# The last pass of a graph network: first half moved into the second convolution's turns

### What is the reference?

```python
h = jnp.maximum(_layernorm(x, axis=-1), 0.0)              # x: 100000 x 64, 25000 edges
x = x + _L0_gnn_ref(h, edge_weight, edge_index, ...)       # four-layer MLP on summed neighbours
h = jnp.maximum(_layernorm(x, axis=-1), 0.0)
x = x + _L1_gnn_ref(h, edge_index, edge_attr_2, ...)       # two convolutions:

def _cgconv(x, edge_index, edge_attr, Wf, bf, Ws, bs, gamma, beta):
    src, dst = (edge_index[0], edge_index[1])
    z = jnp.concatenate([x[dst], x[src], edge_attr], axis=-1)
    m = jax.nn.sigmoid(z @ Wf + bf) * jax.nn.softplus(z @ Ws + bs)
    agg = jax.ops.segment_sum(m, dst, num_segments=x.shape[0])
    mu = jnp.mean(agg, axis=0)
    var = jnp.var(agg, axis=0)
    agg = (agg - mu) * jax.lax.rsqrt(var + BN_EPS) * gamma + beta
    return agg + x
h = jax.nn.relu(_cgconv(x, ...))
out = jax.nn.relu(_cgconv(h, ...))
```

### What was edited?

The table is cut into 49 units of 16 columns. In the turns of the second convolution, SyncE loads a unit of x1 and of the first aggregate. VectorE centres x1, scales the aggregate, and after ScalarE's squares makes the standard deviation and scales with a ReLU. TensorE sums offset row, aggregate and layer norm, ScalarE takes the ReLU, and SyncE stores the unit in y_tab, which is free by then. The last pass loads x1, that result and the second aggregate, each into four buffers; it no longer uses GpSimd and ScalarE. In both convolutions the scatter follows one group behind instead of two, the four key rows of a group are compared in one instruction out of one bank, and the attributes' transpose moves to another bank.

```diff
-                        if past(n, 2):
-                            c_scatter(n - 2, b, k)
+                        if past(n, 1):
+                            c_scatter(n - 1, 1 - b, k)
...
-                    for k in range(GT):
-                        t = GT * c + k
-                        dve.wait_ge(S["c_r"], t + 1)
-                        wait(dve, S["c_v"], t + 1 - 2 * GT)
-                        v.tensor_scalar(out=same[:, k // 2, k % 2, b * P:(b + 1) * P], in0=psum[k % 2][0:P, 0:P],
-                                        scalar1=e_key[:, b, 0, k:k + 1], scalar2=None, op0=ALU.is_equal)\
-                            .then_inc(S["c_same"], 1)
+                    dve.wait_ge(S["c_r"], c + 1)
+                    wait(dve, S["c_v"], GT * (c - 1))
+                    v.tensor_tensor(out=same[:, :, :, b * P:(b + 1) * P].rearrange("p a k j -> p (a k) j"),
+                                    in0=psum[0][0:P, 0:GT * P].rearrange("p (k j) -> p k j", j=P),
+                                    in1=e_key[:, b, 0, :].unsqueeze(2).to_broadcast([P, GT, P]), op=ALU.is_equal)\
+                        .then_inc(S["c_same"], 1)
...
+                def r_front(m, b):
...
+                    dve.wait_ge(S[f"r_x{b}"], (m - b) * 8 + 16 + extra)
...
+                    r_step(v.tensor_reduce(out=f_stat[:, 0, 0:UC], in_=cols(r_x[b]), axis=AX.X, op=ALU.add))
...
+                    v.tensor_tensor(out=cols(r_x[b]), in0=cols(r_x[b]), in1=b8(f_stat[:, 0, 0:UC]),
+                                    op=ALU.subtract).then_inc(S["r_xc"], 1)
...
+                    v.tensor_tensor(out=cols(r_a[b]), in0=cols(r_a[b]),
+                                    in1=bn_s[:, 0, 0, :].unsqueeze(1).to_broadcast([128, UC, D]),
+                                    op=ALU.mult).then_inc(S["r_p"], 1)
+                    dve.wait_ge(S["r_sq"], m + 1)
+                    v.tensor_reduce(out=f_stat[:, 2, 0:UC], in_=cols(r_sq), axis=AX.X, op=ALU.add)\
+                        .then_inc(S["r_ss"], 1)
...
+                    newton(r_step, f_stat[:, 3, 0:UC], f_stat[:, 4, 0:UC], f_stat[:, 5, 0:UC])
+                    v.scalar_tensor_tensor(out=cols(r_x[b]), in0=cols(r_x[b]), scalar=0.0,
+                                           in1=b8(f_stat[:, 4, 0:UC]), op0=ALU.max, op1=ALU.mult)\
+                        .then_inc(S["r_h"], 1)
+
+                def c_back_and_unit(n, b, c_back=c_back):
+                    c_back(n, b)
...
+                        r_front(n, b)
...
                     if past(n, 1):
                         c_results(n - 1, 1 - b)
+                    if i and past(n, 2):
+                        r_results(n - 2, b)
+                    if i and past(n, 1) and (not isinstance(n, int) or n - 1 < NU):
+                        r_squares(n - 1, 1 - b)
...
+                def r_sums(m, b):
...
+                    for q in range(2):
+                        bank, part = psum[1 + 2 * q], slice(q * W, (q + 1) * W)
+                        wait(pe, S["r_out"], 2 * (m - 1) + q + 1 if past(m, 1) else 0)
+                        t_.matmul(bank[:, :], ones3[:, :], t_row[:, 0].rearrange("p c d -> p (c d)"),
+                                  start=True, stop=False)
+                        t_.matmul(bank[:, :], ident[:, :], r_a[b][:, part], start=False, stop=False)
+                        t_.matmul(bank[:, :], ident[:, :], r_x[b][:, part], start=False, stop=True)\
+                            .then_inc(S["r_sum"], 1)
+
+                def c_back_and_unit(n, b, c_back=c_back):
+                    c_back(n, b)
+                    if past(n, 1):
+                        r_sums(n - 1, 1 - b)
...
+            for m in range(NB):
+                dve.wait_ge(S[f"f_in{m % 4}"], 48 * (m // 4 + 1) + (48 if m == NB - 1 else 0))
+                v.tensor_tensor(out=cols(l_a2[m % 4]), in0=cols(l_a2[m % 4]),
+                                in1=bn_s[:, 1, 0, :].unsqueeze(1).to_broadcast([128, BLK, D]),
+                                op=ALU.mult).then_inc(S["f_p"], 1)
+                if m:
+                    f_result(m - 1)
+            f_result(NB - 1)
...
+                    t_.matmul(bank[:, :], ones3[:, :], t_row[:, 1].rearrange("p c d -> p (c d)"),
+                              start=True, stop=False)
+                    t_.matmul(bank[:, :], ident[:, :], l_r[m % 4][:, part], start=False, stop=False)
+                    pe.wait_ge(S["f_p"], m + 1)
+                    t_.matmul(bank[:, :], ident[:, :], l_a2[m % 4][:, part], start=False, stop=True)\
                         .then_inc(S["f_sum"], 1)
```

More of the change, by code:

```diff
@@ L48 @@
 AHEAD = 25
+UC = 16
+UW = UC * D
+NU = (NCOL + UC - 1) // UC
 KA, KB = 112, P - 112
@@ L126, in __call__, with by_pairs @@
         self.eng.wait_ge(self.sem, self.start + self.count)
-def by_pairs(eng, total, body, ahead=1):
-    body(0, 0)
-    body(1, 1)
+def by_pairs(eng, total, body, ahead=1, first=2):
+    for g in range(first):
+        body(g, g % 2)
     end = 2 * ((total - ahead) // 2)
-    with eng.Fori(1, end // 2) as h:
+    with eng.Fori(first // 2, end // 2) as h:
         body(2 * h, 0)
@@ L147, in body @@
             back(g - 1, 1 - parity)
-    by_pairs(eng, total, body)
+    by_pairs(eng, total, body, first=4)
     back(total - 1, (total - 1) % 2)
@@ L231, in gnn_kernel @@
         at[0] = 0
-        for name in ("l_x1", "l_keep", "l_a1", "l_a2", "l_xc", "l_sq"):
-            carve(name, 1 if name == "l_sq" else 2, BLK * D)
+        for name in ("l_x1", "l_r", "l_a2"):
+            carve(name, 4, BLK * D)
         assert max(at[0], at_m) <= EG * W
@@ L236, in gnn_kernel @@
         y_in, z_sq, z_nrm, h_t = (views[k] for k in ("y_in", "z_sq", "z_nrm", "h_t"))
-        l_x1, l_keep, l_a1, l_a2, l_xc, l_sq = (
-            views[k] for k in ("l_x1", "l_keep", "l_a1", "l_a2", "l_xc", "l_sq"))
+        l_x1, l_r, l_a2 = (views[k] for k in ("l_x1", "l_r", "l_a2"))
         h_keep = area
@@ L246, in gnn_kernel @@
         pre_z = wide[:, :]
-        relu2 = pre_ht
+        r_x = [blk[0][:, k * UW:(k + 1) * UW] for k in range(2)]
+        r_a = [blk[1][:, k * UW:(k + 1) * UW] for k in range(2)]
+        r_sq, r_o = wide[:, 0:UW], wide[:, UW:2 * UW]
         m_stat = sb("m_stat", [128, 2, 4, Q * GC])
@@ L291, in block_parts, with unit_parts @@
                     (tab[MAIN:MAIN + lanes, :], tile[0:lanes, w:w + D])]
+        def unit_parts(tab, tile, m):
+            if not isinstance(m, int) or m < NU - 1:
+                return [(main(tab)[:, bass.ds(m * UW, UW)], tile)]
+            w = (LASTC - 1) * D
+            return [(main(tab)[:, m * UW:m * UW + w], tile[:, 0:w]), (tab[MAIN:MAIN + PN, :], tile[:, w:w + D])]
         def load_block(eng, tile, tab, m, done):
@@ L406, in _ @@
                         sp.wait_ge(S["d_sq"], n - i - 3)
+                    if i == 1 and m < 2:
+                        sp.wait_ge(S["r_sum"], 2 * NU)
                     load_block(sp, d_slot[m % 4], agg_tab[i], m, S[f"d_in{m % 4}"])
[L410 to L420, removed]
@@ L437, in _, with load_unit @@
-            store_out(NB - 1)
+                if i == 0:
+                    def load_unit(m):
+                        for name, tab, tiles in (("r_x", x1_tab, r_x), ("r_a", agg_tab[0], r_a)):
+                            for there, here in unit_parts(tab, tiles[m % 2], m):
+                                sp.dma_start(here, there).then_inc(S[f"{name}{m % 2}"], 16)
+                    sp.wait_ge(S["bn_done"], 1)
+                    load_unit(0)
+                    load_unit(1)
+                    for m in range(NU):
+                        if m + 2 < NU:
+                            sp.wait_ge(S["r_sum"], 2 * (m + 1))
+                            load_unit(m + 2)
+                        sp.wait_ge(S["r_out"], 2 * (m + 1))
+                        for there, here in unit_parts(y_tab, r_o, m):
+                            sp.dma_start(there, here).then_inc(S["r_stored"], 16)
@@ new lines, in load_last @@
+            def load_last(m):
+                if m >= 4:
+                    sp.wait_ge(S["f_out"], Q * (m - 3))
+                for tab, tiles in ((x1_tab, l_x1), (y_tab, l_r), (agg_tab[1], l_a2)):
+                    load_block(sp, tiles[m % 4], tab, m, S[f"f_in{m % 4}"])
+            sp.wait_ge(S["r_stored"], landed(NU - 1, 0) + 16)
+            for m in range(4):
+                load_last(m)
+            for m in range(NB):
+                sp.wait_ge(S["f_out"], Q * (m + 1))
+                store_block(sp, out, blk[m % 2], m, S[f"f_stored{m % 2}"])
+                if m + 4 < NB:
+                    load_last(m + 4)
@@ L592, in _ @@
                 by_pairs(pool, EG, c_group)
-                for n in (EG - 2, EG - 1):
-                    for k in range(GT):
[L595 to L620, removed]
+                for k in range(GT):
+                    c_scatter(EG - 1, (EG - 1) % 2, k)
         def newton(step, var, y, t):
@@ L798, in _, with offset_row, f_result @@
             step.phase()
```

(129 more changed lines are left out.)

66 lines of the change are left out of this document (9 added, 57 removed).

### What did one profiled run look like?

One profiled execution on the slowest core, in us unless ns is written; L12 is line 12 of the kernel. 1 busy time (PEld: TensorE's weight loads), 2 busy tenths in 40 slices (PEclk: granted clock), 3 DMA queues, 4 the chain that ended last, 5 costly groups with the idle time before them and its releaser, 6 DMA issues.

```text
span 5783.4 us, 54340 instructions
## 1 busy us (share of the span) xinstructions
PE 3053.1 (53%) x13700; PEld 2147.5 (37%) x13700; DVE 2889.9 (50%) x5953; ACT 1659.3 (29%) x3124; POOL 3727.1 (64%) x3287
## 2 busy tenths in 40 slices
PE   6863333433343888887444444436444444265556
PEld 4642222222222666665333333325333333242122
DVE  8964444444442666665444444423222222159998
ACT  4521111111112555554323323313222222122222
POOL 8877777777764333332888888845888888625554
PEclk8765555555556888898555555556555555577778
DMA  5521111111113333332111111123111111164443
GB/s 170 193 53 14 14 14 14 14 14 14 14 14 92 144 144 144 144 144 95 20 18 19 18 19 19 18 71 130 19 19 19 19 19 19 13 256 166 164 174 129
DMA packets 442855, 404.15 MB, mean 70 GB/s; under 512 B 388380, under 2 KB 388880, under 8 KB 408944
## 3 DMA queue, kind: packets, MB, share of 16 engines
q1 hardware_dynamic: 51528, 335.42, 15.4%
q0 software_dynamic: 390400, 67.21, 11.9%
q10 hardware_dynamic: 808, 0.17, 0.0%
HBM read 244.29 MB, written 155.27 MB: 69 GB/s over the span
## 4 chain that ended last, share of the span: by engine, by line
issue 24%; POOL 17%; PE 13%; DVE 9%; DMA 4%; ACT 1%; POOLq 0%; DVEq 0%; SPq 0%; ACTq 0%
POOL e_buf L466 11%; PE bank L1217 5%; POOL agg_tab L472 4%; DMA agg_tab<-v_buf,s_idx 3%; PE bank L1209 2%; DVE area L774 2%; DVE m_stat L767 2%; PE bank L1215 1%; PE bank L1362 1%; PE bank L1385 1%; PE bank L1387 1%; PE bank L1389 1%; DVE f_stat L629 1%; DVE f_stat L625 1%; DVE f_stat L628 1%
## 5 line engine op out<-in xcount | busy, mean ns | idle before, releaser
L1196 PE MATMUL bank<-ident,e_key 125*125 125x125 f32 x1600 | 434.7, 431 | 1538.1 <-DVE same L726 773.3
L487 POOL DMA_INDIRECT y_tab<-v_buf,to_i x400 | 794.6, 1987 | 366.4 <-issue 282.3
L1196 PEld LDWEIGHTS bank<-ident,e_key 125*125 125x125 f32 x1600 | 359.8, 318 | 1585.3 <-DVE same L726 801.7
L472 POOL DMA_INDIRECT agg_tab<-v_buf,s_idx x400 | 805.6, 2014 | 215.0 <-issue 133.3
L466 POOL DMA_INDIRECT e_buf<-agg_tab,g_idx x400 | 491.5, 1229 | 189.9 <-issue 121.0
L481 POOL DMA_INDIRECT area<-in_x,end_i x400 | 532.9, 1332 | 123.7 <-issue 121.6
L466 POOL DMA_INDIRECT e_buf<-x_tab,g_idx x400 | 498.7, 1247 | 132.6 <-issue 119.5
L767 DVE TENSOR_REDUCE m_stat<-area 128x8 f32<-128x512 f32 x400 | 272.0, 681 | 354.1 <-ACT area L1068 347.7
L519 POOL TENSOR_SCALAR m_stat<-m_stat 128x32 f32<-128x32 f32 (+1 forms) x400 | 92.9, 232 | 551.4 <-DVE m_stat L767 490.4
L1209 PE MATMUL bank<-ident,area 128*128 128x128 f32 x2000 | 322.5, 313 | 223.3 <-DVE area L774 219.5
L988 ACT ACTIVATE v_buf<-bank 125x128 f32<-125x128 f32 (+2 forms) x400 | 151.4, 380 | 873.4 <-DMA y_tab<-v_buf,to_i 793.7
(11 more groups left out here) (189 smaller groups left out, 7721.0 us busy)
## 6 DMA issues: line engine op xcount, KB each, us to landing
agg_tab<-wide SPq DMA_DIRECT2D x52, 992.0 KB, 12.1
area<-agg_tab SPq DMA_DIRECT2D x48, 1024.0 KB, 6.7
y_tab<-wide SPq DMA_DIRECT2D x24, 1024.0 KB, 4.5
area<-y_tab SPq DMA_DIRECT2D x24, 1024.0 KB, 5.0
area<-in_x SPq DMA_DIRECT2D x24, 1024.0 KB, 8.2
x_tab<-area SPq DMA_DIRECT2D x24, 1024.0 KB, 4.3
blk<-agg_tab SPq DMA_DIRECT2D x24, 1024.0 KB, 7.3
area<-x_tab SPq DMA_DIRECT2D x24, 1024.0 KB, 5.2
```

The costliest lines, as they stand in the source:

```text
L472: g.indirect_dma_start(out=tab[:, :], out_offset=bass.IndirectOffsetOnAxis(ap=s_idx[:, b, e, k:k + 1], axis=0), in_=vals[:, b, k, e, :], i ...
L487: g.indirect_dma_start(out=y_tab[:, :], out_offset=bass.IndirectOffsetOnAxis(ap=to_i[:, e, t:t + 1], axis=0), in_=vals[:, t // GT % 2, t % ...
L1196: return t_.matmul(bank[0:P, at_c:at_c + P], e_key[:, b, e, k:k + 1].to_broadcast([P, P]), idp, start=True, stop=True)
```

### How fast was the old version?

| what | before |
|---|---|
| time, median of 3 runs | 5791.78 us |
| the profiled execution: time, span | 5785.21 us, 5783.4 us |
| TensorE (PE) busy | 3053.1 us, 53% |
| VectorE (DVE) busy | 2889.9 us, 50% |
| ScalarE (ACT) busy | 1659.3 us, 29% |
| GpSimd (POOL) busy | 3727.1 us, 64% |
| granted TensorE clock, mean | 0.63 of full speed |
| data moved by DMA | 404.15 MB, mean 70 GB/s |

### What did the forecast say?

It took VectorE to pace the last pass, and GpSimd's gathers and scatters the second convolution's turns. 5792 - 335 (last pass) - 35 (drains) + 170 (longer turns) gave about 5590 us, 8 times in 10 between 5450 and 5720.

### Did it help?

New time over old: 0.9475, so faster.

The kernel after takes 5489.82 us (median of four runs, 5480.77 to 5493.67) against 5792.1 us: a ratio of 0.9475, 95% interval 0.9458 to 0.9491. It is 302 us faster. The profiled execution after took 5480.77 us with a span of 5479.0 us.

A forecast was written before the change was run, and what follows sets the result against it.

The forecast's parts named there:

- The last pass falls by 335 us, to 12 us a block: Last pass: 12 us a block for mixed reads and writes, 25 blocks about 300 us instead of about 635.
- The drains give 35 us: End of each convolution: scatters one group earlier, four fewer in the drain, saving 15 to 20 us twice, 35 in all.
- A new loop lengthens the second convolution's turns to 25 us and gives 170 us back: Second convolution: unit arithmetic chained across TensorE, ScalarE and VectorE lengthens turns from 21.5 us, 3.5 us over 50 turns.
- Loads may delay the chained scatters: Second convolution: loads of 1.5 MB a turn may delay the chained scatters; no separate size given.
- slow case: Loop at half clock, scatters behind loads: turns 30 us (425 us lost), last pass 14 us a block, about 5840 us.

The follow-up runs named there:

- the narrow arithmetic: Kernel after with the units' arithmetic cut to one column and no Newton steps, here also with their transfers from one partition only: 5379.0 us in one run.

### Why was the prediction right in its direction and off in two sizes?

The main cause of the measured 302 us is the last pass, which fell from 636.8 to 240.1 us. VectorE, busy about 24 us a block, set its pace; now a block starts every 9.2 us, with the DMA engines busy without a gap at 426 GB/s. Two things made the difference, and one run takes them apart. With GpSimd's elementwise work merely moved to VectorE in the kernel before, the centring behind the result of the block before, the last pass took 535.8 us and the kernel 5693.72 us, so doing without GpSimd alone is worth 101 us there. (With the centring earlier in the block VectorE waited 125 us for TensorE, and the kernel took 5819.98 us, as long as before within 0.5%.) The other 296 us are, by difference, the arithmetic that left the pass, together with the new form (four buffers, results straight from the sums) that this allowed.

What VectorE's 94% meant, the prediction did not see: it took it all for work. Its forecast of the pass did not hang on this, as it priced the new pass by the new work. With GpSimd's three operations cut to one column, and every VectorE instruction kept, the last pass of the kernel before took 379.5 us, 10.3 us a block less. Of these, 8.5 us were small steps: a step of 0.19 us that started inside a GpSimd operation ended with it, 3.5 to 4.4 us later. The Trainium skill, on its page "SBUF — State Buffer", section "Who interferes with whom", has VectorE share one of its two pairs of ports with GpSimd: a VectorE operation with two inputs in SBUF contends with a GpSimd operation that reads SBUF, one in a mode that uses both pairs of ports contends too, whichever was issued first blocks the other for the whole instruction, and a reduction does not contend. The trace agrees: with and without GpSimd's work the step with two inputs took 689 and 192 ns on average, the reduction 2276 and 2279 ns. The step on integers, of a kind that the section lists among those that can enter such a mode, took 1999 and 183 ns.

The steps of the prediction, one by one:

- **The last pass falls by 335 us, to 12 us a block.** Mis-sized: it fell by 397 us. The 12 us came from the 421 GB/s of a stretch of loads, marked down for reads and writes together. No mark-down was needed: the mix ran at 426 GB/s, 9.8 us a block. TensorE, forecast at 11 to 12 us a block or less at the full clock, had a granted clock of 0.99 in the pass and did a block in 8.9 us; that was the pace up to 5334 us, while there were blocks loaded ahead, and the transfers were the pace from there.
- **The drains give 35 us.** Near: from the last turn's start to the end of the statistics the first convolution took 136.5 us instead of 158.5 and the second 135.6 instead of 157.9, 44 us in all. Slightly longer turns of the first convolution, which the prediction did not price, took 9 us of it back (49 turns in 1044.2 us instead of 1035.4).
- **A new loop lengthens the second convolution's turns to 25 us and gives 170 us back.** Mis-sized, and only in part the wait that was forecast: the turns took 23.5 us, a mean over all that was 21.0 us before, which gives back 120 us. That the units' arithmetic is the larger part of this, and not their transfers, is shown by four corners: 21.5 us a turn with neither, 22.1 with the transfers alone, 23.55 with the arithmetic alone, 23.5 with both. The loop is real: with the transfers cut away the chain of waits runs over TensorE, VectorE and ScalarE alone, in rounds of 21.6 to 25.9 us. Its time was put at 27 us at half clock, less with a faster TensorE; the mean granted clock rose from 0.50 to 0.66 there. In the kernel after itself, though, the chain runs over GpSimd and the landing of its scatters and gathers and not over TensorE and VectorE, so the loop is a second limit of nearly the same length.
- **Loads may delay the chained scatters.** They do, and the prediction put no price of its own on it: landing scatters are 25.5% of the chain of the kernel after from 4000 to 4900 us. By themselves the transfers cost 0.6 us a turn. Taking them away beside the arithmetic did not shorten the turns, as the loop takes their place; the kernel took 5462.79 us so, 27 us less, of which the profiled runs place 10.8 us in the second convolution's drain and statistics. The Trainium skill's page "DMA: Bandwidth & Descriptors", section "Queues, rings and completion order", says that a DMA engine serves the queues that have work for it in turn, a packet at a time. The trace after agrees so far as GpSimd waited 64.2 us in 980 for landing scatters while the units' loads and stores went through another queue, waits that are not there without the transfers.

The two sizes, 62 us in the last pass and 50 us in the turns, both erred to the slow side and together account for the 100 us between the forecast of 5590 us and the measured 5490. The sum of the prediction's slow case does not come out: turns of 30 us and 14 us a block give about 5900 us by its own terms, and not 5840.

How the arithmetic acts is shown only in part. Without the transfers, GpSimd's idle time ahead of a scatter rose from 0.31 us with the narrow arithmetic (51.9 us over 165) to 0.66 us with the full (100.0 us over 152), which is 1.4 us a turn of four; and a gather took 1.29 us of GpSimd instead of 1.24, which is 0.4 us over eight. That is nearly all of the 2.0 us there. With the transfers the arithmetic costs 1.4 us a turn, and GpSimd's waits for landing scatters rise with it from 18.8 to 57.4 us in 900; why full arithmetic makes a landing wait longer stays open.

### What carries over to other kernels?

A busy VectorE beside a busy GpSimd is first to be checked for steps that take many times their usual length: their time comes back when GpSimd's elementwise work goes elsewhere, even to VectorE itself, if it stands there where its inputs and its buffers are ready. Work that moves into the idle time of an earlier stage is priced by the loop that it makes from one turn to the next, since an order that lets one turn's result wait for another engine's end can set the turn though every engine has room. And a wait in the chain (here GpSimd's on its scatters) can have a second limit of the same length right behind it: only taking it away shows whether the turn becomes shorter.

### What was not expected of the hardware?

- Loads and stores together, four blocks of about 1 MB each round, ran at 426 GB/s with a DMA share of 1.01, as fast as loads alone (421 GB/s).
- A VectorE step of 32 values a partition took 4.4 us inside a GpSimd operation, 23 times its 0.19 us, and was counted as busy throughout; the reductions of 2.28 us beside it were not touched.
- The indirect DMA instructions that GpSimd issues grew only a little beside a busy VectorE: a gather from 1.24 to 1.29 us when the units' full arithmetic ran.
